# Routing weights of the expert projections: a DRAM store and broadcast loads in place of spreading matmuls

## The edit

The transposed weights of a group (16 rows of 512 float32) are copied from PSUM to SBUF and stored to DRAM by a transfer that ScalarE issues. SyncE then loads, for two experts at a time, their rows into all 128 partitions by a broadcast transfer of 512 KB, into a ring of three buffers; a buffer is loaded again when VectorE has made both products from it. VectorE reads the weights from SBUF. The spreading matmuls, the split into bf16 parts and the spreading matrix are gone; the weights are transposed in float32. To make room, the third ring buffer lies over buffers that only the attention layer uses, and a buffer of the scan weights lies over the first. The transposed weights have one buffer of one group.

```diff
+RB_E, RB_RING = 2, 3
...
-        rw_rest = sb("rw_rest", [P, GT, E])
-        rw_parts = sb("rw_parts", [P, GT, PARTS, E], BF16)
-        rwT = sb("rwT", [PARTS * E, T], BF16)
-        spread = sb("spread", [PARTS * E, E, P], BF16)
+        rwT = sb("rwT", [E, GN])
+        rw_rows = nc.dram_tensor("rw_rows", [2, NG, E, GN], F32, kind="Internal").ap()
...
+            sp.wait_ge(qparts_ready, NG)
+            sp.wait_ge(wtf_ready, 1)
+            for layer in range(2):
+                for g in range(NG):
+                    sp.wait_ge(rw_stored, 16 * (NG * layer + g + 1))
+                    for e in range(0, E, RB_E):
+                        n = rb_n(layer, g, e)
+                        if n >= RB_RING:
+                            sp.wait_ge(xs_ready, RB_E * (n - RB_RING + 1))
+                        sp.dma_start(rb[n % RB_RING],
+                                     rw_rows[layer, g, e:e + RB_E, :].rearrange("(o e) t -> o e t", o=1)
+                                     .broadcast_to([P, RB_E, GN])).then_inc(rb_loaded[n % RB_RING], 16)
...
-            after(pool.memset(spread[:, :, :], 0.0))
-            for part in range(PARTS):
-                after(pool.affine_select(out=spread[:, :, :], in_=spread[:, :, :], compare_op=ALU.not_equal,
...
                     take("rT", FFN_STAGE[layer], g)
-                    act.activation(rwT[:, GN * g:GN * g + GN], misc_b[0:PARTS * E, 0:GN], ACT.Copy).then_inc(rwT_ready, 1)
+                    if n:
+                        act.wait_ge(rw_stored, 16 * n)
+                    act.activation(rwT[:, :], misc[0:E, :], ACT.Copy).then_inc(rwT_ready, 1)
+                    act.wait_ge(rwT_ready, n + 1)
+                    act.dma_start(rw_rows[layer, g, :, :], rwT[:, :]).then_inc(rw_stored, 16)
...
-                    pe.wait_ge(rparts_ready, n + 1)
-                    transposes(("rT", stage, g), [misc_b[0:PARTS * E, P * a:P * a + P] for a in range(GT)],
-                               [rw_parts[:, a, :, :].rearrange("p a b -> p (a b)") for a in range(GT)], ident_b[:, :])
+                    pe.wait_ge(rw_ready, n + 1)
+                    transposes(("rT", stage, g), [misc[0:E, P * a:P * a + P] for a in range(GT)],
+                               [rw[:, GT * g + a, :] for a in range(GT)], ident[:, :])
...
-            def spread_weight(ps, g, e):
-                pe.matmul(ps, spread[:, e, :], rwT[:, GN * g:GN * g + GN], start=True, stop=True).then_inc(rb_ready, 1)
...
-                    pe.wait_ge(rwT_ready, NG * layer + g + 1)
                     for e in range(E):
                         beside("P", layer, g, e)
-                        k = xs_n(layer, g, e)
-                        if k >= 3:
-                            pe.wait_ge(xs_ready, k - 2)
-                        spread_weight(bank(k % 3), g, e)
                         if g or e >= LAG:
                             project_expert(layer, *divmod(E * g + e - LAG, E))
...
-            def scale_tile(k, weights, src):
-
-                dve.wait_ge(rb_ready, k + 1)
+            def scale_tile(layer, g, e):
+
+                k, n = xs_n(layer, g, e), rb_n(layer, g, e)
+                if e % RB_E == 0:
+                    dve.wait_ge(rb_loaded[n % RB_RING], 16 * (n // RB_RING + 1))
                 if k >= XS_RING:
                     dve.wait_ge(xs_lo_ready, k - XS_RING + 1)
-                dve.tensor_tensor(xs[:, k % XS_RING, :], weights, src, ALU.mult).then_inc(xs_ready, 1)
+                dve.tensor_tensor(xs[:, k % XS_RING, :], rb[n % RB_RING][:, e % RB_E, :],
+                                  xnT[:, GN * g:GN * g + GN], ALU.mult).then_inc(xs_ready, 1)
```

More of the change, by code:

```diff
@@ L310, in xs_n, with rb_n @@
         return (layer * NG + g) * E + e
+    def rb_n(layer, g, e):
+        return xs_n(layer, g, e) // RB_E
     def scaled_n(layer, i, e):
@@ L353, in hybrid_block_kernel @@
         qkv = sb("qkv", [P, GT, D + 2 * HD])
-        turn_c = sb("turn_c", [P, GT, H + 1, HH])
-        turn_s = sb("turn_s", [P, GT, H + 1, HH])
-        rest = sb("rest", [P, GT, H + 1, HD])
+        turn = sb("turn", [P, 2 * GT * (H + 1) * HD])
+        at_rest = GT * (H + 1) * HD
+        turn_c, turn_s = (turn[:, a:a + at_rest // 2].rearrange("p (t h d) -> p t h d", t=GT, h=H + 1)
+                          for a in (0, at_rest // 2))
+        rest = turn[:, at_rest:2 * at_rest].rearrange("p (t h d) -> p t h d", t=GT, h=H + 1)
+        w_tf = sb("w_tf", [P, P])
+        rb_own = sb("rb", [P, RB_RING - 1, RB_E, GN])
+        rb = [rb_own[:, a, :, :] for a in range(RB_RING - 1)] + \
+             [turn[:, 0:RB_E * GN].rearrange("p (e t) -> p e t", e=RB_E)]
+        w_u = rb_own[:, 0, 0, 0:PR * ALPHA].rearrange("p (a b) -> p a b", a=PR)
+        w_v = sb("w_v", [P, PR, ALPHA])
+        w_uv = sb("w_uv", [P, PR])
+        w_lam = sb("w_lam", [P, PR])
+        w_b = sb("w_b", [PR, PR])
+        w_c = sb("w_c", [PR, PR])
+        w_p = sb("w_p", [PR, D])
         after_a = sb("after_a", [P, T + GN + NT * D + GN + XS_RING * GN])
@@ L416, in hybrid_block_kernel @@
         out_sum = [after_q[:, at_end + 2 * D:at_end + 4 * D].rearrange("p (r d) -> p r d", r=2),
-                   sb("out_sum1", [P, 2, D])]
+                   w_v[:, :, :].rearrange("p (a b) c -> p a (b c)", a=2)]
         pair_sums = qkv[:, :, :].rearrange("p t w -> p (t w)")[:, 0:GN]
@@ L424, in hybrid_block_kernel @@
         raw = {"q": fqT, "k": fkT, "v": fqT, "o": fkT}
[L426 to L433, removed]
         sigmoids = kT[:, :].bitcast(F32).rearrange("p (a n) -> p a n", a=2)
@@ L487, in hybrid_block_kernel @@
         att_ready, attT_ready, wo_copied = sem("att_ready"), sem("attT_ready"), sem("wo_copied")
-        logit_copied, gate_arg, gate_exp, rparts_ready, rwT_ready = (
-            sem(n) for n in ("logit_copied", "gate_arg", "gate_exp", "rparts_ready", "rwT_ready"))
-        rb_ready, xs_ready, xs_used = sem("rb_ready"), sem("xs_ready"), sem("xs_used")
+        logit_copied, gate_arg, gate_exp, rw_ready, rwT_ready = (
+            sem(n) for n in ("logit_copied", "gate_arg", "gate_exp", "rw_ready", "rwT_ready"))
+        rw_stored, rb_loaded = sem("rw_stored"), [sem(f"rb_loaded{n}") for n in range(RB_RING)]
+        xs_ready, xs_used = sem("xs_ready"), sem("xs_used")
         xs_hi_ready, xs_lo_ready = sem("xs_hi_ready"), sem("xs_lo_ready")
@@ L622, in _ @@
                       allow_small_or_imprecise_dtypes=True).then_inc(consts, 1)
-            after(pool.memset(spread[:, :, :], 0.0))
-            for part in range(PARTS):
-                after(pool.affine_select(out=spread[:, :, :], in_=spread[:, :, :], compare_op=ALU.not_equal,
-                                         fill=1.0, base=-E * part, pattern=[[-1, E], [0, P]],
-                                         channel_multiplier=1))
             def split_weights(w):
@@ L1506, in gate_softmax @@
                 after(dve.reciprocal(gcol[:, 0, :], gcol[:, 2, :]))
[L1507 to L1516, removed]
-            def scale_tile(k, weights, src):
-                dve.wait_ge(rb_ready, k + 1)
+                dve.tensor_tensor(w, w, col(0), ALU.mult).then_inc(rw_ready, 1)
+            def scale_tile(layer, g, e):
+                k, n = xs_n(layer, g, e), rb_n(layer, g, e)
+                if e % RB_E == 0:
+                    dve.wait_ge(rb_loaded[n % RB_RING], 16 * (n // RB_RING + 1))
                 if k >= XS_RING:
                     dve.wait_ge(xs_lo_ready, k - XS_RING + 1)
-                dve.tensor_tensor(xs[:, k % XS_RING, :], weights, src, ALU.mult).then_inc(xs_ready, 1)
+                dve.tensor_tensor(xs[:, k % XS_RING, :], rb[n % RB_RING][:, e % RB_E, :],
+                                  xnT[:, GN * g:GN * g + GN], ALU.mult).then_inc(xs_ready, 1)
             def scaled_low(k):
@@ L1620, in project @@
                         k = xs_n(layer, g, e)
-                        scale_tile(k, bank(k % 3), xnT[:, GN * g:GN * g + GN])
+                        scale_tile(layer, g, e)
                         if g or e:
```

## The program it belongs to

```python
rw = _gating(hidden_states, sim_matrix, gates).reshape(b, t, E)     # E = 16
q = jnp.einsum('btc,ech,bte->bth', hidden_states, q_proj, rw)
k = jnp.einsum('btc,ech,bte->bth', hidden_states, k_proj, rw)
v = jnp.einsum('btc,ech,bte->bth', hidden_states, v_proj, rw)
scores = jnp.einsum('bqh,bkh->bqk', q, k) * scale
attn = softmax(where(causal, scores, -inf))
ao = jnp.einsum('bqk,bkh->bqh', attn, v)
out = jnp.einsum('bth,ehc,bte->btc', ao, o_proj, rw)
```

## Baseline

| What | Before |
|---|---|
| Median of three runs | 1290.45 us |
| The profiled execution, its own time | 1299.72 us |
| Its span in the profile | 1297.9 us |
| PE busy | 1143.8 us (88%) |
| DVE busy | 817.1 us (63%) |
| ACT busy | 628.3 us (48%) |
| POOL busy | 211.3 us (16%) |
| Share of the chain that ended last: PE, DVE, ACT | 66%, 21%, 8% |
| DMA, mean over the span | 6 GB/s |

### One profiled run, no edit

The page is one execution under the profiler, slowest core; times in us unless marked ns, Lnnn a source line. Parts: engine busy times, 40 slices in busy tenths (PEclk is TensorE's granted clock), DMA queues, the critical chain, the costliest instruction groups (busy, mean ns, idle before and its releaser), DMA issues.

```text
span 1297.9 us, 17706 instructions
## 1 busy us (share of the span) xinstructions
PE 1143.8 (88%) x6098; PEld 612.2 (47%) x6098; DVE 817.1 (63%) x2100; ACT 628.3 (48%) x1274; POOL 211.3 (16%) x306
## 2 busy tenths in 40 slices
PE   3888989988998889889999988988889999989996
PEld 2533323222222322226666655655555666656765
DVE  5768788878898899216445445765576544445433
ACT  1345456645576667862322246455433232245544
POOL 3310430043000000000000013424120000024333
PEclk9979689977899999999999989999999999989999
DMA  4000110000000000000000000000000000000000
GB/s 123 1 1 1 33 34 1 1 1 1 2 1 1 1 1 1 1 1 1 1 1 1 1 1 1 1 1 1 1 1 1 1 1 1 1 1 9 10 9 9
DMA packets 8761, 8.26 MB, mean 6 GB/s; under 512 B 1856, under 2 KB 6512, under 8 KB 8672
## 3 DMA queue, kind: packets, MB, share of 16 engines
q1 hardware_dynamic: 6944, 6.42, 1.7%
q0 software_dynamic: 288, 0.41, 0.1%
q10 hardware_dynamic: 1440, 0.30, 0.1%
HBM read 6.01 MB, written 1.05 MB: 5 GB/s over the span
## 4 chain that ended last, share of the span: by engine, by line
PE 66%; DVE 21%; ACT 8%; issue 4%; POOL 1%; DMA 0%; ACTq 0%; POOLq 0%; DVEq 0%
PE psum L1155 23%; DVE m_part L1402 10%; PE psum L1032 10%; PE psum L1237 6%; PE psum L1013 5%; PE psum L984 5%; PE psum L1192 4%; PE psum L935 3%; PE psum L1143 3%; PE psum L1227 3%; DVE fm L1628 2%; ACT probs L756 2%; ACT o_sb L876 2%; DVE xn L1314 1%; PE psum L991 1%
## 5 line engine op out<-in xcount | busy, mean ns | idle before, releaser
L1402 DVE TENSOR_REDUCE m_part<-psum 128x1 f32<-128x384 f32 (+4 forms) x620 | 345.2, 617 | 62.9 <-PE psum L984 44.5
L756 ACT ACTIVATE probs<-psum 128x512 f32<-128x512 f32 x544 | 294.6, 600 | 169.0 <-PE psum L1013 135.2
L984 PE MATMUL psum<-kT,after_q 56*128 56x128 bf16 (+3 forms) x832 | 200.1, 337 | 32.8 <-DVE m_part L1402 26.9
L1523 DVE TENSOR_TENSOR after_a<-psum,xnT 128x512 f32<-128x512 f32 x128 | 88.3, 691 | 179.9 <-PE psum L1143 179.2
L1013 PE MATMUL psum<-after_q,kT 59*128 59x512 bf16 x544 | 181.1, 413 | 16.4 <-ACT probs L756 14.9
L852 ACT ACTIVATE xs_halves<-after_a 128x512 fp32r<-128x512 f32 x128 | 81.0, 633 | 214.9 <-DVE after_a L1523 214.9
L1032 PE MATMUL psum<-probs,v_ones 128*32 128x512 f32 x1088 | 159.4, 661 | 0.0
L1237 PE MATMUL psum<-w_expert_o,aoT 128*128 128x512 f32 x384 | 121.0, 430 | 23.6 <-ACT after_q L892 8.0
L1155 PE MATMUL psum<-xs_halves,w_expert_q 128*128 128x512 f32 x384 | 124.7, 434 | 13.6 <-ACT xs_halves L852 10.8
L984 PEld LDWEIGHTS psum<-kT,after_q 56*128 56x128 bf16 x832 | 63.2, 101 | 133.0 <-DVE m_part L1402 110.4
L648 POOL TENSOR_TENSOR qkv<-o_sb,v_ones 128x512 f32<-128x512 f32 x32 | 41.1, 1285 | 496.9 <-ACT v_ones L876 496.9
(11 more groups left out here) (211 smaller groups left out, 1258.7 us busy)
## 6 DMA issues: line engine op xcount, KB each, us to landing
X<-in_L_attn_a_x_dram SPq DMA_DIRECT2D x4, 256.0 KB, 6.3
out_dram<-X SPq DMA_DIRECT2D x4, 256.0 KB, 2.3
w_u<-in_L_attn_b_W_U_dram POOLq DMA_DIRECT2D x1, 128.0 KB, 3.2
w_v<-in_L_attn_b_W_V_dram POOLq DMA_DIRECT2D x1, 128.0 KB, 6.2
w_qkv<-in_L_attn_a_Wq_dram ACTq DMA_DIRECT2D x1, 64.0 KB, 3.0
b_qkv<-in_L_attn_a_bq_dram ACTq DMA_DIRECT2D x1, 64.0 KB, 4.2
b_o<-in_L_attn_a_bo_dram ACTq DMA_DIRECT2D x1, 64.0 KB, 4.7
w_o<-in_L_attn_a_Wo_dram ACTq DMA_DIRECT2D x1, 64.0 KB, 3.8
```

The lines of the kernel that those rows point to most:

```text
L756: act.activation(probs[:, n % P_RING, :], st_bank(n), ACT.Exp, scale=SCALE_A).then_inc(probs_ready, 1)
L984: last = pe.matmul(mx_bank(n)[:, w * a:w * a + w], qT[lo:lo + QK_ROWS, i % Q_RING, P * (j0 + a):P * (j0 + a) + P], kT[lo:lo + QK_ROWS, P * ...
L1402: dve.tensor_reduce(m_part[:, j0:j0 + nj, r, piece], mx_bank(n)[:, 0:nj * nk * P].rearrange("p (a b) -> p a b", a=nj), AX_X, ALU.max).then ...
L1523: dve.tensor_tensor(xs[:, k % XS_RING, :], weights, src, ALU.mult).then_inc(xs_ready, 1)
```

## On the chip

Run time went down by 4.4%.

The kernel after took 1234.99 us (median of four runs, 1233.04 to 1241.67); the kernel before took 1292.8 us (median of four, 1289.05 to 1297.21). The ratio is 0.956, 95% interval 0.951 to 0.961: 57.8 us faster. The prediction was 1253 us with a range of 1245 to 1274, so the direction was right and the gain came out larger than the range allowed. The profiled execution of before was 7 us above its median and that of after on its median, so the two spans (1297.9 and 1233.3 us) lie further apart than the medians, by 64.6 us.

The account below looks back on a forecast made before the run. The prediction took TensorE to bound the projection stages. From 1290.5 us it took 41 us for the removed spreading matmul and added 4 us of new waits, giving 1253 us, range 1245 to 1274.

Parts of the forecast that it names:

- TensorE bounds the projections, VectorE and ScalarE do not: Projection stages, per expert: TensorE 2.31 us plus 0.32 us for the spreading matmul, VectorE only 1.37 us, ScalarE 0.63 us.
- The removed matmul is worth 128 experts times 0.32 us, 41 us: Projection stages: dropping the spreading matmul from TensorE's path saves 0.32 us for each of 128 experts, 41 us.
- The loads stay hidden: Projection stages: 64 broadcast loads of 512 KB need about 114 GB/s, are asked for about 9 us ahead, cost no time.
- reading the weights from SBUF in place of PSUM changes nothing for VectorE: VectorE's product in the projections: two SBUF operands take 681 ns against 691 at line 1531, so no change.
- The feared slow case: Broadcast loads: 128 partitions reading the same 4 KB hold them to about 60 GB/s; about 1510 us; chance of slower 0.09.
- 4 us come back as new waits: Projections, where VectorE does gating or scan: TensorE's cover shrinks from 5.2 to 4.6 us, 4 us of new waits.
- The rest of the kernel, counted as nothing: Small VectorE and GpSimd work off the path, dropped by the change: counted as nothing.

## Review

### Why the prediction was right in direction and wrong in size

The main cause of the 57.8 us is that TensorE no longer makes the spreading matmul in the projection stages, which it bounds. With that matmul left out of the kernel before, a constant in place of the weights that it spread and no transfer added, the kernel took 1241.63 us against 1291.47; with a bf16 matmul of the same shape put back into the kernel after, it took 1284.25 us.

**TensorE bounds the projections, VectorE and ScalarE do not.** Right. In a quiet group (16 experts with no gating work between them) TensorE is busy for 34.3 of 35.0 us after the change, VectorE for 22.2 us. Such groups fell by 7.7 us, TensorE's busy time in them by 8.1 us.

**The removed matmul is worth 128 experts times 0.32 us, 41 us.** This step failed: the term measured 62 us. The cost was read off the chain of waits, which gave the matmul 0.32 us and took the 2.31 us of the nine expert matmuls as theirs. A quiet group fell from 42.8 to 35.0 us, 0.48 us an expert or 62 us for 128. Of the 0.48 us, 0.21 are the matmul: with 128 rows in place of 48 one put back into the kernel after costs 38.4 - 35.0 = 3.4 us a group, in either type. The other 0.28 us come with the weight loads. The weights of the spreading matmul have 48 rows, those of the expert matmuls 128; its load and the next expert's, 0.09 and 0.19 us long, add their 0.28 us to the time, where between matmuls of 128 rows they add nothing. The two projection stages took 362.3 us with a 48-row bf16 matmul per expert and 326.3 us with a 128-row one, 36 us apart, of which up to 5 are the clock's (13.2 and 3.4 us at half clock in the stages). In float32r they took 369.1 and 326.5 us, 43 us apart at nearly the same clock (3.7 and 3.4 us). So more hangs on the number of rows than on the matmul. Two other readings fell: a 48-row matmul with no wait on any engine cost as much, and one in the expert matmuls' own type cost more (44.3 us a group).

The page of before held the sign: the expert matmul's q weight took 434 ns on the mean and its k weight 406, and ahead of the q loads stood 30.4 us of "issue". In the trace of before the starts of two expert matmuls lie 0.23 us apart, but around the spreading matmul there are three gaps of 0.32 to 0.33 us in a row. Its weight loads there (start us, us, what, idle before):

```profile
639.84 0.66 PEld L1155 LDWEIGHTS psum<-xs_halves,w_expert_v 128*128 128x128 f32 x3
640.86 0.09 PEld L1143 LDWEIGHTS psum<-rwT,spread 48*128 48x128 bf16 x1 [0.36 <-issue]
641.18 0.30 PEld L1155 LDWEIGHTS psum<-xs_halves,w_expert_q 128*128 128x128 f32 x2 [0.23 <-issue]
```

The Trainium skill, TensorE: Matmul & The Clock Gate, section "Step-by-step: what each phase is for", says that a weight load is pulled ahead of running matmuls when the row groups do not conflict or it goes to the background buffer, and that the row count does not matter for the load's time. The traces agree on the time (92 ns for 48 rows, 96 ns for 128, both bf16), but a 48-row load behind a 128-row matmul was not pulled ahead: it started 0.33 us after that matmul, with its own. In float32r a 128-row load at the same place started with the matmul ahead, and a 48-row load behind a 48-row matmul started 0.22 us before its own. The same page, section "The mechanism", says that loads overlap with matmuls only where the row groups differ. Here the trace disagrees: among the expert matmuls each load of 128 rows, 0.19 us long, starts together with the matmul of 128 rows ahead of it, the matmuls start 0.23 us apart, and the loads hide entirely.

**The loads stay hidden.** Right. 512 KB landed in 3.5 to 3.7 us on the median where three buffers stand ready and a pair of experts lasts 4.2 us, less than the 4.6 us that the prediction took from the nine matmuls in the chain. With no loads at all, a constant in place of the weights, the two stages took 311.9 us, with them 311.6 us. That reading the weights from SBUF in place of PSUM changes nothing for VectorE was right too: the product took 692 ns on the median either way. The feared slow case, 128 partitions reading one 4 KB stretch of DRAM, did not arise: slices reached 360 GB/s.

**4 us come back as new waits.** Right in kind and near in size, but not all that came back. Inside the two stages TensorE waited 9.2 us for the halves of the products (their high and low parts) after the change and 5.4 us before, 3.8 us more, where VectorE does gating or scan work. Yet the quiet groups promise 62 us and the stages gave 52.0 us, so 10 us are missing. Of the 128 spreading matmuls six ran ahead of a stage's first expert matmul and six while TensorE waited for ScalarE's copy of the q sums; the 62 us leave out eight such and not twelve, which makes 2 us. TensorE spent 20.7 us of the stages at half clock after the change and 17.0 us before, worth up to 2 us. Some 2 us remain without an account.

**The rest of the kernel, counted as nothing.** A small miss, its cause open. With the 48-row bf16 matmul put back into the kernel after, the projections cost what they cost before (362.3 against 363.6 us), yet the kernel was still faster than before by a ratio of 0.995 (0.992 to 0.998), about 6 us. It did not come with the spreading matmul: the kernel before without that matmul took 50 us less, and its projections alone 51.7 us less. In the profiles it shows in the attention layer ahead of the projections: over the first 450 us the mean granted clock was 0.89 in the kernel before and 0.87 with only the spreading matmul left out, against 0.94 in the kernel after and 0.92 and 0.93 with a bf16 matmul of 48 and of 128 rows put back into it, and the first expert matmul came at 578.3 and 578.4 us against 563.0, 566.2 and 565.6 us. Part of this is the choice of executions: the first two were profiled in executions 7 us above their medians, the kernel after on its median. But the mean granted clock of whole runs points the same way: its median was 0.953 in 19 runs of the kernel before and 0.963 in ten runs with the 48-row bf16 matmul put back. The change dropped the bf16 split of the weights on VectorE, a matrix built on GpSimd, and moved buffers there. The matrix is not it: GpSimd was idle for 19 us after building it, and it is gone from the kernel that started its projections at 578.4 us too. Why that layer spent less time at half clock was not isolated.

Together: 62 us for the matmul and the loads it exposed, less 10 us in the projections, plus about 6 us elsewhere, is 58 us; the prediction had 41 less 4, 37 us.

### What to carry to other kernels

What a small matmul costs between large ones is not its own length in the chain of waits: measure from the start of the matmul ahead to the start of the second one after it, and compare with the undisturbed pitch. If the weights of a matmul have fewer rows than those around it, look at when its load and the next one start. Where such a matmul has to stay, filling it up to all 128 rows is worth a try: between 48 and 128 rows in a matmul put back 128 times, the projections differed by 36 us in bf16 and 43 us in float32r, with no transfer needed for it. A spreading matmul filled up with zeros was not run.

Broadcast loads from DRAM are a cheap way to fill all partitions where the DMA queues are idle, as long as the ring covers the landing time. As TensorE gets faster, count anew for how long it can live on its buffers while VectorE does something else.

### What the runs showed of the hardware

- A 48-row weight load between 128-row matmuls is exposed, and so is the 128-row load after it. The price of the pair was 0.28 us in bf16 and 0.37 us in float32r; the 48-row load itself took 92 ns in bf16 and 183 ns in float32r, which is about the difference, and the 128-row load after it 186 ns. A second 48-row matmul right behind the first cost only 0.20 us.
- With 128 rows, changing between float32r and bf16 and back, and to another PSUM bank, cost nothing: 38.42 us for a group of 16 experts against 38.37 us for float32r alone.
- A broadcast of 4 KB from DRAM into 128 partitions (512 KB written) landed in 3.6 to 3.7 us on the median and ran at up to 360 GB/s in a slice of 0.9 us.
- From 450 us to the end of the attention layer, at a granted clock of 1.00 (2.4 GHz), the kernels ran at one pace: the last 103 intervals between its exponentials took 65.4 us in each of seven traces. Ahead of that the mean granted clock ranged from 0.87 to 0.94 (full speed with stretches at 1.2 GHz) between kernels whose work there is nearly the same.
